# A click-through tower on 8 cores: the first 16 rows in two chunks of 8, the second also gathered and spread on the chip, and gathers paced anew

### What does this kernel compute?

```python
e = jnp.stack([tbl_0[ids[:, 0]], ..., tbl_38[ids[:, 38]]], axis=1)        # (2048, 39, 16)
def _cin_layer(x0, xk, W, b):
    out = jnp.einsum('bhd,bmd,shm->bsd', xk, x0, W) + b[None, :, None]
    return jax.nn.relu(out)
x1 = _cin_layer(e, e, W1, b1)      # W1 (128, 39, 39)
x2 = _cin_layer(e, x1, W2, b2)     # W2 (128, 128, 39)
z = jnp.concatenate([x1.sum(axis=-1), x2.sum(axis=-1)], axis=-1)
h = jnp.concatenate([z, dense_ctx], axis=1)
h = jnp.maximum(h @ W_top1 + b_top1, 0.0)
h = jnp.maximum(h @ W_top2 + b_top2, 0.0)
return h @ W_top3
```

### What was edited?

Chunk 0 (16 rows, two tiles, six gathers) becomes two chunks of 8 rows (one tile, three gathers each). Both are spread by TensorE (`select`), chunk 1 from slot 1 on into banks 5 and 7, and neither goes through HBM. ScalarE keeps the four copies of a chunk by one instruction in place of four. The warm-up has 6 products, not 12. Piece 2 of W2 is loaded once chunk 0 is gathered, pieces 3 and 4 once chunk 1 is; casts and low parts of W2 stand at other places of the order. The first three tiles have another order of slots (7, 10 and 7 of them, where it was 4, 10 and 10), with wide slots of a tile right behind its own chain slots. From tile 2 on the chunks are as before. Gathers: 12 ahead and 4 in tile 0 as before, then 6 in each of tiles 1 to 4 (5 before), 5 in 5 to 7, then 2, 2, 2, 1 in tiles 8 to 11 (2, 4, 3, 2 before).

```diff
--- before.py
+++ after.py
 HALVES = [1, 4]
-WHOLE = 5
+WHOLE = 6
 TR = P // D
-CHUNK_ROWS = [2 * TR] * 4 + [4 * TR] * 6
+NEAR = 2
+CHUNK_ROWS = [TR] * NEAR + [2 * TR] * 3 + [4 * TR] * 6
 ROWS_PER_CORE = sum(CHUNK_ROWS)
 NQ = len(CHUNK_ROWS)
...
+X1_AT = [MAXC - TR * D] * NEAR + [0] * (NQ - NEAR)
 TILES = [n // TR for n in CHUNK_ROWS]
 TILE0 = [r // TR for r in ROW0]
...
 X1, Z2 = RING, RING + 1
+KEPT_BANK, OTHER_BANK = [0, RING - 1], [1, Z2]
...
+FIRST_PERIODS = ["CCCCWWW", "CWCWCWCWWW", "CWCWCWC"]
...
+wide = []
 for p in range(NT):
     SLOT0.append(len(SLOTS))
     chain = [(p, n) for n in CHAIN]
-    wide = [(p - 1, n) for n in WIDE] if p > 0 else []
-    for kind in PERIOD:
-        of = chain if kind == "C" else wide
-        if of:
-            SLOTS.append(of.pop(0))
+    wide += [(p, n) for n in wide_of(p)]
+    for kind in FIRST_PERIODS[p] if p < len(FIRST_PERIODS) else PERIOD:
+        SLOTS.append((chain if kind == "C" else wide).pop(0))
+    assert not chain
 SLOT0.append(len(SLOTS))
 SLOTS += [(NT - 1, n) for n in LAST_PERIOD]
 NS = len(SLOTS)
...
-NEXT_MULTIPLY_AT = [7] * KT
-NEXT_AT = [11] * KT
+SELECT_AT = 1
+NEXT_MULTIPLY_AT = [0, 11]
+NEXT_AT = [5, 16]
+NEXT_TURN_AT = [5, 15]
+NEXT_KEEP_AT = [5, 16]
+NEXT_RELU_AT = [5, 17]
+NEXT_SPLIT_AT = [3, 15]
 TURN_X0_AT = 20
 MULTIPLY_AT = [0, 4, 8, 12, 16, 20, 24]
...
 HEAD = 3
-WARM = 11
-NEAR = 4
-LAST_LOW_AT = 1
+WARM = 6
+LOW_W2_AT = {0: 2, 1: 3, 3: 4}
...
-            plan("multiply", NEXT_MULTIPLY_AT[e] if q == 0 else at((MULTIPLY_AT if q == 1 else AHEAD_MULTIPLY_AT)[e]), (q + 1, e))
+            plan("multiply", NEXT_MULTIPLY_AT[q] if q < 2 else at((MULTIPLY_AT if q == 2 else AHEAD_MULTIPLY_AT)[e]), (q + 1, e))
     else:
         ahead, lists = (0, PAIRS_IN) if q + 1 == FIRST else (1, SPREAD_PAIRS_IN)
         for i, some in enumerate(lists):
...
+    ats = [NEXT_AT[q]] * KT if q < 2 else [at(k) for k in (FIRST_AT if q + 1 < FIRST else SPLIT_AT if q + 1 == FIRST else SPREAD_AT)]
     for e, k in zip(order_of(q + 1), ats):
         plan("contract", k, (q + 1, e))
-    turn = at(TURN_X0_AT) if q > 0 else 10
+    turn = at(TURN_X0_AT) if q > 1 else NEXT_TURN_AT[q]
     plan("turn_x0", turn, q + 1)
-    plan("keep_x0", turn + 2, q + 1)
-    plan("relu_x1", ats[-1] + 1, q + 1)
-    plan("split_x1", ats[-1] + (1 if q + 1 < FIRST else 2), q + 1)
+    plan("keep_x0", turn + 2 if q > 1 else NEXT_KEEP_AT[q], q + 1)
+    plan("relu_x1", ats[-1] + 1 if q > 1 else NEXT_RELU_AT[q], q + 1)
+    plan("split_x1", ats[-1] + (1 if q + 1 < FIRST else 2) if q > 1 else NEXT_SPLIT_AT[q], q + 1)
 for t in range(NT):
...
-SHARED, SHARED_GROUPS = [1, 2], [1, 3]
-SHARED_AT = 14
+SHARED, SHARED_GROUPS = [2, 3], [1, 3]
+SHARED_AT = {9: 2, 20: 3}
 EARLY_GATHERS = 12
-PER_PERIOD = [4] + [5] * 7 + [2, 4, 3, 2] + [4, 3, 2, 2] * 5
+PER_PERIOD = [4] + [6] * 4 + [5] * 3 + [2, 2, 2, 1] + [4, 3, 2, 2] * 5
...
             sp.dma_start(b1c[:, :], b1.rearrange("(p a) -> p a", a=1)).then_inc(b1_in, 16)
             sp.dma_start(lane0[:, 0, :], b2.rearrange("(a s) -> a s", a=1).broadcast_to([P, S])).then_inc(b2_in, 16)
-            sp.wait_ge(near, 16 * NEAR)
-            sp.wait_ge(gathered[0], 16 * (GATHERS[0] - NEAR))
-            for i in range(FIRST_LOADS, PIECES):
-                load_w2(i)
-            for q in range(1, NQ):
+            for q in range(NEAR):
+                sp.wait_ge(gathered[q], 16 * GATHERS[q])
+                for i in [FIRST_LOADS] if q == 0 else range(FIRST_LOADS + 1, PIECES):
+                    load_w2(i)
+            for q in range(NEAR, NQ):
                 u = q % 2
                 each = GATHERS[q] * D
                 sp.wait_ge(gathered[q], 16 * GATHERS[q])
                 for j in range(PER):
                     third = emb[j * M:(j + 1) * M, GATHER0[q] * D:GATHER0[q + 1] * D]
-                    sp.dma_start(fields[q - 1, :, j * each:(j + 1) * each].rearrange("(c i) n -> i c n", c=2),
+                    sp.dma_start(fields[q - NEAR, :, j * each:(j + 1) * each].rearrange("(c i) n -> i c n", c=2),
                                  third.unsqueeze(1).broadcast_to([M, 2, each])).then_inc(fields_out[u], 16)
                 sp.wait_ge(fields_out[u], 16 * PER * loads(q))
...
-                        pool.wait_ge(bank_full, SLOT0[p] + (i if p == 0 else 2 * i) + 1)
+                        pool.wait_ge(bank_full, SLOT0[p] + (i if p == 0 else min(2 * i, 8)) + 1)
...
             def multiply(q, e):
...
-                if q >= 2:
+                if q >= 2 * NEAR:
                     act.wait_ge(bank_full, SLOT0[TILE0[q - 1] + 1])
-                act.activation(x1h[:, u, 0:n], ps[:, X1, 0:n], ACT.Relu, bias=b1c[:, :]).then_inc(high_set, 1)
+                act.activation(x1h[:, u, X1_AT[q]:X1_AT[q] + n], ps[:, X1, 0:n], ACT.Relu, bias=b1c[:, :]).then_inc(high_set, 1)
                 act.wait_ge(high_set, q + 1)
                 act.activation(ps[:, X1, 0:n], ps[:, X1, 0:n], ACT.Relu, bias=b1c[:, :]).then_inc(x1_set, 1)
...
-            def keep_tile(g):
-                act.wait_ge(picked, g + 1)
-                act.copy(fac[:, 0, g, 0:cols(0)], ps[0:KR, g, 0:cols(0)]).then_inc(kept, 1)
+            def keep_tiles(q):
+                act.wait_ge(picked, 2 * q + 1)
+                act.copy(fac[:, q, 0:KEPT, 0:cols(q)],
+                         ps[0:KR, KEPT_BANK[q], 0:KEPT * cols(q)].rearrange("p (g n) -> p g n", g=KEPT)).then_inc(kept, 1)
             def load_tile(q, g):
...
                 act.copy(w2h[:, piece(i)], w2f[:, piece(i)]).then_inc(w2_high, 1)
-            for i in range(EARLY_PIECES):
-                high_w2(i)
-            for g in range(KEPT):
-                keep_tile(g)
-            keep_x0(0)
-            high_w2(EARLY_PIECES)
+            high_w2(0)
+            keep_tiles(0)
+            high_w2(1)
             act.wait_ge(b1_in, 16)
             relu_x1(0)
-            for i in range(EARLY_PIECES + 1, PIECES):
-                high_w2(i)
-            load_groups(SHARED[0])
+            keep_x0(0)
+            high_w2(2)
+            high_w2(3)
+            keep_tiles(1)
+            high_w2(4)
             for s in range(NS):
                 t, n = SLOTS[s]
-                if s == SHARED_AT:
-                    load_groups(SHARED[1])
+                if s in SHARED_AT:
+                    load_groups(SHARED_AT[s])
                 if s == HIGH_W1_AT:
                     act.wait_ge(w1_sum, 1)
...
                                   ALU.mult).then_inc(first_pair_set, 1)
-            def multiply_first(e):
+            def multiply_near(q, e):
                 f, g = EDGES[e]
-                n = cols(0)
+                n = cols(q)
+                dve.wait_ge(kept, q + 1)
+                if e == 0:
+                    wait(dve, x1_sum, q)
                 if g < KEPT:
-                    dve.wait_ge(kept, g + 1)
-                    later = fac[:, 0, g, 0:n]
+                    later = fac[:, q, g, 0:n]
                 else:
-                    dve.wait_ge(kept, KEPT)
-                    dve.wait_ge(picked, g + 1)
-                    later = ps[0:KR, g, 0:n]
-                dve.tensor_tensor(pair[:, e, 0:n], later, fac[:, 0, f, 0:n], ALU.mult).then_inc(first_pair_set, 1)
+                    dve.wait_ge(picked, 2 * q + 2)
+                    later = ps[0:KR, OTHER_BANK[q], (g - KEPT) * n:(g - KEPT + 1) * n]
+                dve.tensor_tensor(pair[:, e, 0:n], later, fac[:, q, f, 0:n], ALU.mult).then_inc(first_pair_set, 1)
             def split_x1(q):
                 u, n = q % 2, cols(q)
                 dve.wait_ge(high_set, q + 1)
                 dve.wait_ge(x1_set, q + 1)
-                if q >= 2:
+                if q >= 2 * NEAR:
                     dve.wait_ge(bank_full, SLOT0[TILE0[q - 1] + 1])
-                dve.tensor_tensor(x1l[:, u, 0:n], ps[:, X1, 0:n], x1h[:, u, 0:n].bitcast(F32),
+                own = slice(X1_AT[q], X1_AT[q] + n)
+                dve.tensor_tensor(x1l[:, u, own], ps[:, X1, 0:n], x1h[:, u, own].bitcast(F32),
                                   ALU.subtract).then_inc(low_set, 1)
...
             dve.wait_ge(w1_in, 32)
             dve.tensor_tensor(w1c[:, :, :], w1c[:, :, :], w1t[:, :, :], ALU.add).then_inc(w1_sum, 1)
-            for i in range(EARLY_PIECES):
-                low_w2(i)
+            low_w2(0)
             for e in range(KT):
-                multiply_first(e)
-            low_w2(EARLY_PIECES)
+                multiply_near(0, e)
+            low_w2(1)
             split_x1(0)
             sum_x1(0)
-            for i in range(EARLY_PIECES + 1, PIECES - 1):
-                low_w2(i)
             dve.wait_ge(b2_in, 16)
             dve.wait_ge(lane0_set, 1)
...
                     add_wide(s, t, n)
-                if k == LAST_LOW_AT:
-                    low_w2(PIECES - 1)
+                if k in LOW_W2_AT:
+                    low_w2(LOW_W2_AT[k])
                 if k == LOW_W1_AT:
                     low_w1()
```

(81 more changed lines are left out.)

### What does the profiler show before the change?

One profiled execution on the slowest core, in us unless ns is written; L12 is line 12 of the kernel. 1 busy time (PEld: TensorE's weight loads), 2 busy tenths in 40 slices (PEclk: granted clock), 3 DMA queues, 4 the chain that ended last, 5 costly groups with the idle time before them and its releaser, 6 DMA issues.

```text
span 325.4 us, 5089 instructions; the slowest of 8 cores (321.4 to 325.4 us)
## 1 busy us (share of the span) xinstructions
PE 310.5 (95%) x1358; PEld 232.5 (71%) x1358; DVE 284.5 (87%) x756; ACT 239.4 (74%) x848; POOL 189.6 (58%) x204
## 2 busy tenths in 40 slices
PE   8968979998998999899999999999999999999997
PEld 3546657786666677677777778687777776788786
DVE  3449989999998988899889898999999988999992
ACT  1236467877667877797888787978797889888971
POOL 6836765567654988978858895878273531111110
PEclk9999999999999999999999999999999999999999
DMA  6453123115018302300150015000500000000000
GB/s 161 109 179 88 28 72 78 22 26 162 5 31 235 100 5 67 116 3 5 27 156 3 7 23 159 3 7 6 164 13 0 2 2 0 0 1 3 0 0 2
DMA packets 14588, 16.82 MB, mean 52 GB/s; under 512 B 4342, under 2 KB 9557, under 8 KB 14559
## 3 DMA queue, kind: packets, MB, share of 16 engines
q1 hardware_dynamic: 11159, 15.32, 16.1%
q0 software_dynamic: 2880, 0.69, 2.7%
q10 hardware_dynamic: 520, 0.48, 0.6%
HBM read 15.21 MB, written 1.26 MB: 51 GB/s over the span
## 4 chain that ended last, share of the span: by engine, by line
PE 71%; DVE 19%; issue 5%; ACT 3%; POOL 0%; DVEq 0%; another core or an unknown queue 0%; POOLq 0%; ACTq 0%
PE ps L911 18%; PE ps L918 16%; PE ps L912 16%; PE ps L843 10%; DVE lanes L721 9%; DVE lanes L733 7%; PE ps L924 4%; ACT ps L616 2%; PE ps L878 1%; DVE pair L646 1%; PE ps L855 1%; PE ps L869 1%; PE ps L838 1%; PE ps L825 1%; PE ps L840 1%
## 5 line engine op out<-in xcount | busy, mean ns | idle before, releaser
L616 ACT ACTIVATE ps<-ps,x 128x128 f32<-128x128 f32 x760 | 209.1, 364 | 56.6 <-PE ps L918 46.5
L911 PE MATMUL ps<-w2h,x1h 128*128 128x512 f32 (+1 forms) x320 | 146.0, 456 | 5.7 <-DVE lanes L733 3.2
L733 DVE TENSOR_TENSOR lanes<-ps,lanes 128x512 f32<-128x512 f32 x190 | 130.3, 686 | 12.6 <-ACT ps L616 7.9
L918 PE MATMUL ps<-w2h,x1l 128*128 128x512 f32 (+1 forms) x320 | 123.7, 388 | 0.8 <-DVE x1l L670 0.4
L912 PE MATMUL ps<-w2l,x1h 128*128 128x512 f32 (+1 forms) x320 | 123.6, 386 | 0.0
L458 POOL DMA_INDIRECT emb<-table,rows x90 | 94.0, 1045 | 32.5 <-issue 20.8
L721 DVE SCALAR_TENSOR_TENSOR lanes<-ps,x,lanes 128x128 f32<-128x128 f32 x360 | 101.5, 345 | 3.6 <-PE ps L918 2.6
L911 PEld LDWEIGHTS ps<-w2h,x1h 128*128 128x128 f32 x320 | 60.2, 188 | 32.0 <-DVE lanes L733 10.7
L912 PEld LDWEIGHTS ps<-w2l,x1h 128*128 128x128 f32 x320 | 60.4, 189 | 15.3 <-issue 7.7
L489 POOL TENSOR_TENSOR lanes<-lanes 128x256 f32<-128x256 f32 x31 | 23.3, 750 | 81.8 <-DVE lanes L733 81.4
L918 PEld LDWEIGHTS ps<-w2h,x1l 128*128 128x128 f32 x320 | 60.0, 188 | 13.9 <-DVE x1l L670 0.8
(11 more groups left out here) (58 smaller groups left out, 134.2 us busy)
## 6 DMA issues: line engine op xcount, KB each, us to landing
fac<-fields SPq DMA_DIRECT2D x30, 234.0 KB
w2f<-w SPq DMA_DIRECT2D x4, 512.0 KB
emb<-table,rows POOLq DMA_INDIRECT x90
fac<-fields SPq DMA_DIRECT2D x11, 117.0 KB
fields<-emb SPq DMA_DIRECT2D x18, 53.6 KB
wt1s<-wt SPq DMA_DIRECT2D x1, 768.0 KB, 6.7
wt2s<-wt SPq DMA_DIRECT2D x1, 512.0 KB, 6.9
fac<-fields ACTq DMA_DIRECT2D x4, 117.0 KB
```

Of the source, the lines that this page charges most:

```text
L616: act.activation(lane, lane, ACT.Copy, scale=x0[:, t, m:m + 1]).then_inc(scaled, 1)
L733: dve.tensor_tensor(own, bank(s), own, ALU.add).then_inc(added, 1)
L911: pe.matmul(dst, part_of_x1(x1h, t), w2h[:, w], start=True, stop=False)
L918: pe.matmul(dst, part_of_x1(x1l, t), w2h[:, w], start=False, stop=True).then_inc(bank_full, 1)
```

### How fast was the old version?

| | before |
|---|---|
| time, median of 3 runs | 328.89 us (328.05 to 331.98) |
| profiled execution, its own time | 327.23 us |
| its span, slowest core (5); the others | 325.4 us; 321.4 to 324.1 |
| PE busy | 310.5 us (95%) |
| DVE busy | 284.5 us (87%) |
| ACT busy | 239.4 us (74%) |
| POOL busy | 189.6 us (58%) |
| chain that ended last | PE 71%, DVE 19%, issue 5%, ACT 3% |
| granted clock, all cores | 1.000 |

### Did it help?

Slower: a run takes 3.4% more time than it did.

The changed kernel takes 340.41 us (median of 4 runs, 338.59 to 342.89) against 328.6 us before (328.05 to 331.98): a ratio of 1.0345, with a 95% interval of 1.0252 to 1.0437, so it is slower by some 11.8 us. The prediction was 324.3 us.

A forecast was written before the change was run, and what follows sets the result against it. VectorE, nearly full from 24 to 104 us, was taken as the bound, then TensorE; idle time ahead counts: 9.4 - 4 - 1 = about 4.5 us won, 328.9 - 4.5 = 324.4; predicted 324.3 us, 8 in 10 between 320.5 and 328.0.

The forecast's parts named there:

- the sum: VectorE's start, 7 to 21 us: 9.4 us idle, minus 4 staying, minus 1 new work, about 4.5 us won.
- the pause: Before TensorE's first slot: a 2.53 us stop the row calls issue; if it stays, that slot opens at 18 to 19.
- the copies: TensorE's chunk 0 copies ahead of the first slot: to begin at about 9 us, with half the columns.
- In every copy half the columns: Chunk 0 after the change: three gathers, and half the columns in every copy, product and contraction.
- The first slot was to open at 16 us: TensorE's first product with W2: opens at 16 us, or 18 to 19 with the pause, against 24.24 before.
- the 2 us estimated: Chunk 0's gathers: some 2 us for the last to land, so copies begin at about 9 us.
- 9.4 us of idle time, of which 4 stay and 1 goes to new work: VectorE, 7 to 21 us: some 4 us idle stays for W2's late pieces, casts, copies; products and split cost about 1.
- are the same as before: Behind chunk 1: chunks unchanged, gathers move with the banks, TensorE full from 104 us, so the 4.5 us gain is kept.
- The rival that the prediction named: VectorE's queue: chunk 1's products await late casts, six gathers a tile delay chunks 3 and 4; 330 us, no separate chance.

### Why was the prediction wrong?

The prediction was 324.3 us, 4.6 us faster, by a sooner first slot and less idle time of VectorE ahead of it. Measured were 340.41 us, 11.8 us slower than before. The main cause is that TensorE ran its start at half its clock, and with it all that hangs on it: three more warm-up products and nothing else brought cores 0 to 3, which held the slowest core in all four executions, 7.05 us back of the 12.65 us that they had lost (medians of their spans). Two faults of placement behind the start, in the work for the chunk of tiles 4 and 5, are together of the same size: 2.6 to 5.05 us for a late request and 3.8 us for a lead that was too short. The three overlap, so they do not add up. For cores 4 to 7 the cause is open in part, as told below.

**The clock, the largest term, was not in the sum.** Before, every core stood at a granted clock of 1.00. After, with the warm-up ended at 8.5 to 9.8 us and the fields landing at 12.0 to 12.7, all eight cores fell to 0.50 (1.2 in place of 2.4 GHz) between 11.5 and 15 us, and stayed there to 20 us on the best core and past 28 us on the worst. The prediction named the pause and the copies, and had no term for the clock. On a core at full clock (seen with nine warm-up products in place of six) tile 0's and tile 1's low parts of x1 are made at 17.8 and 28.6 us, on the worst core of the changed kernel at 22.0 and 37.1. With these three products more and nothing else changed, cores 0 to 3 had a median span of 327.55 us, in place of 334.6, where 321.95 were to be reached; with the load fault below mended first, the same step is worth 4.6 us (324.95 in place of 329.55). The time of the whole chip did not follow (339.85 us), since cores 4 to 7 still lost the clock. The Trainium skill, page "TensorE: Matmul & The Clock Gate", section "HAM oscillation — how this bites in real kernels", tells of a wait for a transfer between stretches of work that lets the clock drop, so that the next stretch starts cold. The traces agree in part. On two cores TensorE idled for 4.1 and 4.0 us for the gathers and began the copies at 0.50; on the other six, with 2.2 to 3.2 us of idle time, it began them at full clock, which fell 0.5 to 2.1 us into the copies, while TensorE was busy. And with nine warm-up products two cores idled for only 0.8 us and still fell to 0.50 between 15 and 16 us. So the wait alone is not the whole of it, and what else lets the clock drop was not separated. Shortening the warm-up in the old kernel alone costs 2.3 us (0.9 to 3.6), where the clock is mostly back within 2 to 4 us.

**"In every copy half the columns" was right and saved nothing.** The prediction took the copies of a chunk of 8 rows for about half the work. The trace of one core of each kernel, first before, then after (durations ns as min/median/max, first and last start, forms):

```profile
L937 PEld LDWEIGHTS ps<-emb,pick x30: 181/183/183, 13.5 to 16.8; 117*117 117x117 f32 x30
L937 PE MATMUL ps<-emb,pick x30: 247/266/266, 13.9 to 16.9; 117*117 117x96 f32 x30
```

```profile
L850 PEld LDWEIGHTS ps<-emb,pick x60: 178/183/322, 12.0 to 30.1; 117*117 117x117 f32 x60
L850 PE MATMUL ps<-emb,pick x60: 253/267/410, 12.0 to 30.1; 117*117 117x48 f32 x40, 117*117 117x32 f32 x20
```

A product of 48 columns takes 267 ns, one of 96 columns 266. The thirty start some 0.11 us apart in both kernels, so the moving columns do not set the pace at this size. What does is most likely the load of the 117 stationary columns in front of each, 183 ns in both; no run separates it. The Trainium skill, same page, section "LDWEIGHTS (loading the stationary operand)", has that time go by the columns of the stationary operand; the trace agrees that the moving columns do not enter. So the set of copies takes 3.2 us at full clock per chunk, and there are now two. The contraction did halve: 14 records take 1.73 us with 128 columns, 3.26 with 256.

**The first slot was to open at 16 us, or at 18 to 19 with the pause.** It opened at 20.6 us on the fastest and 23.5 us on the slowest core. The gathers landed at 12.0 and not at 9 us, since the last took 4.9 us to land behind its instruction and not the 2 us estimated, a term that no row showed; the copies took 4.2 us; and the pause was not 2.5 us but, on the slowest core, 3.3 us of TensorE and 5.3 us of VectorE. The step was also measured against the wrong core: 24.24 us was the old kernel's one core with a pause, others opened at 21.3 and 22.1 us. Of the 5 to 8 us expected here, the kernel with nine warm-up products and the request moved showed 4.2, on core 1: first low part at 17.6 us, where it was 21.8.

**"9.4 us of idle time, of which 4 stay and 1 goes to new work" started from the wrong core.** The 9.4 us of VectorE's idle time between 7 and 21 us hold that one core's pause; the other seven cores of the old kernel have 6.8 to 8.0 in the same stretch. In the changed kernel it is 10.65 us on the slowest core, and even with the clock held and the request moved it is 6.6 on core 1, where it was 6.85. So the 4.5 us of the sum were not there to be won in that stretch.

**The later chunks "are the same as before", so the gain was to be kept.** That step failed in two places, both outside the sum. The first: ScalarE asks for two of the five shifted copies of tiles 4 and 5, and did so at slot 20, the fourth of tile 2, where it had been the first of tile 2; that was at 50.2 us on the slowest core, although the fields had been ready for SyncE's requests at 43.9. VectorE waits 2.1 us for the transfer and TensorE 2.9 us for VectorE. With that request alone moved to slot 16 the kernel took 336.15 us, 4.3 less. The second: tile 2 has seven slots in place of ten, and the products and contractions of the next chunk are placed by fractions of the stretch, so that a product had two or three slots of lead over its contraction, where it always had three. TensorE waited for products, VectorE then for TensorE. With these contractions two slots later, in a kernel with the clock held (by twelve warm-up products and by waiting for all six gathers) and the request at slot 16, cores 0 to 3 went from 326.5 to 322.7 us, 0.75 us above the kernel before.

**The rival that the prediction named** was that chunk 1's products stand behind late casts and that six gathers a tile delay the fields of tiles 4 to 7, with 330 us. Its direction was right, and fields of tiles 4 and 5 did come late, but by the place of ScalarE's request. With the old slot numbers for the gathers the time stayed (336.06 against 336.17 us), with 1.3 us less on cores 0 to 3. Whether chunk 1's products alone, behind the late casts, cost anything was not tried.

**What stays open.** With all three mended cores 0 to 3 are back at 322.7 us, 11.9 of the 12.65 us, though with all six gathers waited for again. Even so core 1 opened its first slot at 19.3 us, 2.0 us sooner than before, and ended at 322.3 us as before: what the start gave, the rest of the parting took back. What it would win with the early start kept and all three mended was not tried. With nine warm-up products and the request moved the median was 324.95 us; if the longer lead took 3.8 us off that too, which is an estimate, it would be 321.2 us, 0.8 us below the kernel before and not 4.6. No kernel of these came under 335 us as a whole chip, so some 7 us of the loss are left on cores 4 to 7. In the two kernels with a full warm-up VectorE stood still for 3 to 8 us at a time between 10 and 22 us on some of cores 4 to 7, TensorE ran out of work with it, and the clock was 0.5 to 0.7 from 20 to 24 us. The cores with the low clock end at 331 to 334 us. The old kernel has such a pause too, of 2.5 us on one core, but its clock stayed at 1.00. What the pause is (the trace has most of it under "issue" and "remote"), and why the new kernel has it longer and on more cores, was not found; nor can the time lost there be divided between pause and clock.

### What carries over to other kernels?

Ask of each change that moves the first data, or shortens the warm-up, what the granted clock does between the two, and look on every core: here three more warm-up products were worth 7 us on four cores, but held the clock through the start on two of the eight only. Before parting a chunk for a sooner start, count what does not shrink with it: a product of 48 columns cost as much here as one of 96, and each part pays all of them. When slots are renumbered, every load and product placed by a slot number or by a fraction of a stretch must be placed anew: hold the moment of a request against the moment at which its source is ready.

### What did the runs show of the hardware?

With the warm-up cut, the granted clock of eight cores that run the same program fell at different moments (0.50 from 12 us on one, 0.76 on average from 12 to 16 us on another) and came back between 20 and 34 us, so one kernel's cores spread over 6.8 us of span, where it had been 4.0. And with ten warm-up products and five filling products of 512 columns each behind them, four cores of eight kept the clock up to 34 us, and the time was the same (339.86 against 340.41 us). A set of thirty products of 48 and 32 columns on 117 stationary columns took 3.17 us at a granted clock of 1.00 and 5.96 us at 0.50.
